# Attention step: the shift of the queries is added by TensorE in the bank, and the second scores come directly behind the turned maxima

### Which function is being tuned?

```python
Q = (decoder_input @ W_q).reshape(B, Sd, HEADS, HEAD_DIM)
K = (encoder_output @ W_k).reshape(B, Se, HEADS, HEAD_DIM)
V = (encoder_output @ W_v).reshape(B, Se, HEADS, HEAD_DIM)
scores = jnp.einsum('bqhd,bkhd->bhqk', Q, K) / jnp.sqrt(jnp.float32(HEAD_DIM))
attn = jax.nn.softmax(scores, axis=-1)
out = jnp.einsum('bhqk,bkhd->bqhd', attn, V).reshape(B, Sd, E)
return out @ W_o + b_o
```

### What does the change do?

A copy of the identity in fp32r (`identr`) is made once. In each step TensorE first multiplies it with the queries into the turning bank (`lay_queries`), as soon as the maxima of heads 0 to 2 are there, and then turns the maxima by a product with the identity that accumulates on top. ScalarE copies the sum to `qa`; `shifted` moves from VectorE to ScalarE. On TensorE `scores(m + 1, 1)` now stands before `bank7_used(m)`, and on VectorE the maxima of head 1 stand before the added attention and the normalising.

```diff
+        identr = sb("identr", [P, P], r32)
...
             act.copy(ident16[:, :], ident).then_inc(S["ident16_s"], 1)
+            act.copy(identr[:, :], ident).then_inc(S["identr_s"], 1)
...
+            def shifted(m):
+                act.wait_ge(S["mT_ps"], m + 1)
+                if m >= 2:
+                    act.wait_ge(S["s2_ps"], 2 * (m - 1))
+                act.copy(qa[:, m % 2, :], bk[turning(m)][:, 0:SEQ]).then_inc(S["qa_s"], 1)
+
             def act_group(m):
                 b, g = m // G, m % G
+                shifted(m)
...
-            def shifted(m):
-                dve.wait_ge(S["mT_ps"], m + 1)
-                if m >= 2:
-                    dve.wait_ge(S["s2_ps"], 2 * (m - 1))
-                cols = slice(m // G * SEQ, (m // G + 1) * SEQ)
-                dve.tensor_tensor(qa[:, m % 2, :], bk[turning(m)][:, 0:SEQ], plain(qst[:, m % G, cols]), ALU.add)\
-                    .then_inc(S["qa_s"], 1)
...
                 if more:
                     maxima(m + 1, 0)
-                shifted(m)
                 if m < 2:
                     weigh(UNITS - 3 + 2 * m)
+                if more:
+                    maxima(m + 1, 1)
                 if g == 0 and b >= 2:
                     add_attention(b - 2, slice(TPB * (b - 2), TPB * (b - 1)))
                 if b > 0 and g in (1, 2):
                     normalise(b - 1, g - 1)
-                if more:
-                    maxima(m + 1, 1)
...
+            def lay_queries(m):
+                pe.wait_ge(S["s1_max"], 4 * m + 3)
+                if m == 0:
+                    pe.wait_ge(S["identr_s"], 1)
+                    pe.wait_ge(S["hid_s"], HB * UNITS)
+                pe.matmul(bk[turning(m)][:, 0:SEQ], identr[:, :], qst[:, m % G, m // G * SEQ:(m // G + 1) * SEQ],
+                          start=True, stop=False)
+
             def turn_maxima(m):
                 pe.wait_ge(S["s1_max"], 4 * (m + 1))
-                if m == 0:
-                    pe.wait_ge(S["hid_s"], HB * UNITS)
                 for t in range(TPB):
-                    ins = pe.transpose(bk[turning(m)][:, t * P:(t + 1) * P], negm[:, m % 2, t, :], ident)
+                    ins = pe.matmul(bk[turning(m)][:, t * P:(t + 1) * P], negm[:, m % 2, t, :], ident,
+                                    start=False, stop=t == TPB - 1)
                 ins.then_inc(S["mT_ps"], 1)
...
             def pe_group(m):
                 more, final = m + 1 < GROUPS, m == GROUPS - 1
+                lay_queries(m)
                 turn_maxima(m)
-                bank7_used(m)
                 if more:
                     scores(m + 1, 1)
+                bank7_used(m)
```

More of the change, by code:

```diff
@@ L200, in build @@
         names = """
-          ld_x0 ld_x1 ld_ctx ld_const ld_small ld_wc ld_fk ld_bl ld_wl ld_wg ld_w12 ld_w3 ld_att stored setup ident16_s v_zero w12_hi w12_lo k_ps k_out k_hi k_lo fixed staged0 staged1 staged2 staged3 kst_s qst_s
+          ld_x0 ld_x1 ld_ctx ld_const ld_small ld_wc ld_fk ld_bl ld_wl ld_wg ld_w12 ld_w3 ld_att stored setup ident16_s identr_s v_zero w12_hi w12_lo k_ps k_out k_hi k_lo fixed staged0 staged1 staged2 staged3 kst_s qst_s
           wg_hi wg_lo v_ps v_ev bl_added stats_s var_s mean_s rstd_s ln1     ln2
```

### What did one profiled run look like?

One profiled execution on the slowest core, in us unless ns is written; L12 is line 12 of the kernel. 1 busy time (PEld: TensorE's weight loads), 2 busy tenths in 40 slices (PEclk: granted clock), 3 DMA queues, 4 the chain that ended last, 5 costly groups with the idle time before them and its releaser, 6 DMA issues.

```text
span 202.9 us, 3668 instructions
## 1 busy us (share of the span) xinstructions
PE 177.9 (88%) x1298; PEld 133.3 (66%) x1298; DVE 141.9 (70%) x413; ACT 94.0 (46%) x167; POOL 43.5 (21%) x55
## 2 busy tenths in 40 slices
PE   5699899899999999999999977997887888789861
PEld 4389599678888888988987855543554445445530
DVE  2979758768556655755555988356778887877785
ACT  2247368445322322363222253745556655665453
POOL 3723356351200000190121005200320000003310
PEclk9999999999999999999999996558799999999999
DMA  6992000011370000000230010000310000000002
GB/s 216 404 401 82 3 0 2 0 52 55 94 200 21 0 0 0 3 0 0 63 92 4 0 34 23 0 0 13 95 52 3 2 2 3 0 3 0 0 0 103
DMA packets 5105, 10.26 MB, mean 51 GB/s; under 512 B 1472, under 2 KB 2752, under 8 KB 4800
## 3 DMA queue, kind: packets, MB, share of 16 engines
q1 hardware_dynamic: 3360, 9.44, 14.3%
q10 hardware_dynamic: 1728, 0.60, 1.2%
HBM read 6.37 MB, written 0.52 MB: 34 GB/s over the span
## 4 chain that ended last, share of the span: by engine, by line
PE 68%; DVE 18%; ACT 5%; issue 5%; DMA 2%; POOL 1%; DVEq 0%; ACTq 0%
PE banks L1165 13%; PE bank L1233 8%; PE bank L981 6%; PE bank L983 5%; PE bank L982 5%; PE bank L1194 5%; DVE negm L835 5%; PE bank L1242 2%; ACT heads_out L501 2%; PE banks L982 2%; PE banks L981 2%; PE banks L983 2%; PE bank L1165 2%; DVE stats L603 2%; PE bank L989 2%
## 5 line engine op out<-in xcount | busy, mean ns | idle before, releaser
L835 DVE TENSOR_REDUCE negm<-bank 128x2 f32<-128x512 f32 x61 | 38.2, 684 | 4.9 <-PE bank L1194 4.7
L493 ACT ACTIVATE raw<-banks 128x1024 f32<-128x1024 f32 x32 | 31.0, 1021 | 22.2 <-PE banks L1219 22.0
L462 ACT ACTIVATE att<-bank 128x512 f32<-128x512 f32 x32 | 19.2, 599 | 45.9 <-PE bank L983 33.1
L1194 PE MATMUL bank<-kst,w 32*128 32x256 f32 x122 | 20.6, 338 | 7.8 <-DVE negm L835 7.8
L1194 PEld LDWEIGHTS bank<-kst,w 32*128 32x128 f32 x122 | 14.4, 205 | 14.1 <-issue 13.6
L274 POOL TENSOR_TENSOR rstd<-vpe,expo 128x4 f32<-128x4 f32 (+1 forms) x9 | 9.0, 999 | 67.9 <-DVE vpe L612 67.9
L981 PE MATMUL bank<-xT,w 128*128 128x512 f32 x48 | 20.1, 420 | 0.7 <-DVE xT L743 0.7
L1233 PE MATMUL bank<-raw,vones 128*32 128x256 f32 x256 | 19.7, 425 | 0.6 <-DVE qx L825 0.6
L1165 PEld LDWEIGHTS banks<-raw,attT 128*128 128x128 f32 x160 | 19.2, 192 | 1.2 <-issue 0.5
L814 DVE SCALAR_TENSOR_TENSOR xs<-banks,rw,xs 128x128 f32<-128x128 f32 x56 | 15.8, 344 | 5.7 <-PE banks L1165 5.6
L1165 PE MATMUL banks<-raw,attT 128*128 128x128 f32 x160 | 19.7, 276 | 0.0
(11 more groups left out here) (200 smaller groups left out, 328.7 us busy)
## 6 DMA issues: line engine op xcount, KB each, us to landing
raw<-in_w SPq DMA_DIRECT2D x1, 2048.0 KB, 9.8
raw<-kx SPq DMA_DIRECT2D x12, 128.0 KB, 2.7
raw<-qx SPq DMA_DIRECT2D x24, 64.0 KB, 2.1
raw<-in_w SPq DMA_DIRECT2D x1, 1024.0 KB, 9.2
xs<-in_x SPq DMA_DIRECT2D x2, 256.0 KB, 3.2
ctxT<-in_ctxT SPq DMA_DIRECT2D x1, 512.0 KB, 4.5
ctx<-in_ctx SPq DMA_DIRECT2D x1, 512.0 KB, 5.8
raw<-in_fixed SPq DMA_DIRECT2D x1, 512.0 KB, 3.8
```

Source lines behind the costliest of these rows:

```text
L462: act.activation(silus[:, k, :], bk[2 * k][:, :], ACT.Silu).then_inc(S["silu_s"], 1)
L493: act.activation(probs[:, m % 2, 2 * r:2 * r + 2, :, :].rearrange("p h k q -> p (h k q)"), pair[r][:, :], ACT.Exp, scale=ATT_SCALE).then_i ...
L835: dve.tensor_reduce(negm[:, m % 2, :, c0:c0 + 1].rearrange("p t c -> p (t c)"), bk[score_bank(m, r)][:, :].rearrange("p (t k) -> p t k", t ...
L1194: ins = pe.matmul(bk[score_bank(m, r)][:, t * SEQ:(t + 1) * SEQ], qst[rows, g, c0 + t * P:c0 + (t + 1) * P], kst[rows, g, c0:c0 + SEQ], st ...
```

### How fast was the old version?

| | before |
|---|---|
| median of 3 runs | 204.8 us (204.58 to 205.59) |
| the profiled execution, its own time | 204.7 us |
| its span in the trace | 202.9 us |
| granted TensorE clock, mean | 0.956 |
| TensorE (PE) busy | 177.9 us, 88% |
| VectorE (DVE) busy | 141.9 us, 70% |
| ScalarE (ACT) busy | 94.0 us, 46% |
| shifting add on VectorE (L845), 16 of them | 6.8 us, 425 ns each |
| row maxima on VectorE (L835), 61 full ones | 38.2 us, 684 ns each |

### What was expected?

The prediction took a loop between TensorE and VectorE, each waiting for the other, to bound the attention steps; 204.8 - 1.2 (full-clock steps) - 1.5 (first steps) + 1.2 (half-clock steps) = 203.3 us, range 201.6 to 205.2.

### What happened to the run time?

Faster: a run takes 3.2% less time than it did.

| | before | after |
|---|---|---|
| median of 10 runs | 205.2 us (201.99 to 207.63) | 197.24 us (196.12 to 198.65) |
| ratio, 95% interval | | 0.9683 [0.9621, 0.9745] |
| the profiled execution, its own time | 204.7 us | 195.74 us |
| its span in the trace | 202.9 us | 194.0 us |
| granted TensorE clock, mean | 0.956 | 0.989 |

Some executions fall into a slower state, and the ratio leaves them out: by it the change makes the kernel 3.2% faster. The medians of all runs differ by 8.0 us, 3.9%; 203.3 us were forecast.

The account below looks back on a forecast made before the run.

Parts of the forecast that it names:

- VectorE's loop closes in about 3.6 us: Attention steps at full clock: without the 0.42 us add and its wait, VectorE's loop closes in about 3.6 us, not 4.10.
- a step of 3.97 us, 0.13 us gained in each of nine: Full-clock attention steps: TensorE becomes the limit at about 3.97 us; 0.13 us gained in some nine steps, 1.2 us.
- 0.3 us of small gaps: Full-clock attention step: about 0.3 us of small gaps laid on top of TensorE's 3.18 + 0.2 + 0.3 us.
- The added work: TensorE per full-clock step: about 0.2 us for laying the queries, about 0.3 us more for second scores running alone.
- four steps stay at half clock and lose 0.3 us each: Four half-clock steps: extra TensorE work costs twice as much, partly regained from idle gaps; 0.3 us lost each, 1.2 us.
- 0.5 us from each of the first three steps: First steps, also weighing expert outputs on VectorE: 0.42 us less and a shorter wait give 0.5 us each, 1.5 us.
- The way to slower that was named: TensorE limits more steps, or its half-clock stretch grows by two; each step pays 0.3 to 0.5 us, 206 us; slower 0.16.
- taking one pair out of that cluster: TensorE: second scores, up to 0.47 us, no longer run beside other row tiles, about 0.3 us more per step.

### Why was the prediction right in its direction and wrong in its size?

The measured gain (205.2 to 197.24 us, 8.0 us) has two causes, of about the same size. First, TensorE's granted clock no longer falls to half in the early steps: with the shift moved to TensorE and ScalarE but the old order kept, the kernel took 200.76 us beside 205.26, 4.5 us less, with the clock held and the later steps as long as before. Second, the new order of scores and maxima ends a mutual wait of TensorE and VectorE in every step: added to that kernel, it makes the whole change and takes another 3.5 us off (200.76 to 197.24 us), with the clock held in both. Two kernels without the moved shift bear this out. Products of no use in TensorE's idle places took the kernel before from 205.26 to 201.07 us by removing nearly 14 of its 17 us at half clock, and the new order on top of them took it to 195.69 us, 1.5 us below the whole change.

- **The forecast: faster, because the scores of head 1 no longer stand behind the turned outputs, and VectorE's loop closes in about 3.6 us.** Right in its mechanism. With the order alone and the add left on VectorE, the nine steps at full clock (steps 6 to 14) took 3.48 us each in place of 3.95 us. The prediction needed both the order and the moved add for this; the order did it alone.
- **The forecast: a step of 3.97 us, 0.13 us gained in each of nine, since TensorE becomes the limit.** TensorE is the limit, but the sum failed in two terms. The 0.3 us of small gaps laid on top don't exist: TensorE is busy for 3.61 of the 3.61 us of a step. The old gaps were waits for VectorE, and they went with the loop. And the gain was counted from a step of 4.10 us, the longest of the nine; their mean was 3.95 us, so a step of 3.97 us would have gained nothing. The added work was right in its sum by luck: TensorE's busy time in a step rose from 3.13 to 3.60 us in the mean of the nine (28.14 and 32.40 us in all), 0.47 us against the forecast 0.5 us, but the order alone added 0.11 us (29.12 us in all; forecast 0.3) and the moved shift alone 0.30 us (30.84 us in all; forecast 0.2, for the laying product only). The gain was 0.35 us per step, 3.2 us over the nine steps, where 1.2 us were forecast.
- **The forecast: four steps stay at half clock and lose 0.3 us each.** This is the step that failed most. The prediction took the clock of the trace before as given, and it was not. In the kernel before TensorE was busy for 1.02 of the 2 us from 121 us on, with waits of 0.98 and 0.88 us, and the clock fell to half behind the first, as the second began; in the changed kernel it was busy for 1.81 us of these 2 us and no half clock followed. Steps 2 to 5 took 5.26 us less (22.04 to 16.78 us), where a loss of 1.2 us stood in the sum. With the moved shift alone they took 18.34 us, so 3.7 us of the 5.26 came with it and its held clock, and the other 1.6 us with the order, which the prediction did not credit there at all. The Trainium skill, "TensorE: Matmul & The Clock Gate", Part 1, says that the clock gate follows how busy TensorE has recently been. The traces agree where 16 products put into idle places removed the first stretch at half clock, for 4.2 us. They don't show what decides in every place: later the changed kernel had TensorE busy for only 0.87 of 2 us, with a wait of 1.13 us, and kept full clock.
- **The forecast: 0.5 us from each of the first three steps, for the add that leaves VectorE.** Too large. The first two steps together gave 0.28 us (0.40 us lost in the first, 0.68 us gained in the second). The moved shift alone gave the same 0.28 us there and the order alone nothing (11.01 us before, 10.73 and 11.00), so in these two steps the gain does come from the moved shift. In the steps at full clock behind them the add was worth nothing as VectorE's time: moved alone, in the old order, it left them at 3.96 us, and VectorE's idle time ahead of the normalising grew from 0.45 to 1.12 us.
- **What the moved shift did bring** is the clock. The laying product by itself isn't enough: with the new order and that product added, the clock still fell, for some 10 us less than with the order alone, and the time was 198.42 us. In the kernels whose clock held without products of no use, the add had left VectorE and TensorE's wait of 0.98 us before the scores of step 3 was gone; and their maxima were turned by products with the identity, 0.61 us of TensorE work for step 1, where those whose clock fell used transposes of 0.38 us. Neither was tried by itself, so which of the two holds the clock stays open.
- **The way to slower that was named: the half-clock stretch grows.** It did not in the changed kernel, but it can. With the order alone the half clock lasted for some 24 us, until about 146 us, and steps 3 to 5 took up to 7.41 us; that kernel still took only 201.28 us, since its nine later steps took 3.48 us each.

That the moved shift costs the steps something at full clock also shows: 3.60 us with it against 3.50 us with the order and the products of no use. The laying product is hidden when the maxima are turned by transposes (3.50 us with it too). The accumulating products that turn the maxima take 0.61 to 0.66 us where the transposes took 0.44 us, which would account for the rest; this is read from the timelines and was not isolated.

### What carries over to other kernels?

When two engines are each at some 80% and wait for each other in turn, look first for an instruction whose input is ready and that stands behind one whose input isn't; here moving it took 4.0 us off nine steps at full clock (35.55 to 31.52 us), and taking 0.42 us of work from VectorE alone shortened them by nothing (35.59 and 35.66 us). Before a half-clock stretch of a trace is put into a sum as it is, look at TensorE's idle time just ahead of it: a change that shortens those waits may remove the stretch, and a few products of no use in them are a cheap test. Then price each part by itself: the best kernel of this study, 195.69 us, has the order and the held clock and leaves the shift where it was.

### What did the runs show of the hardware that was not expected?

- The granted clock fell to half although no single wait of TensorE in the 10 us ahead of it was longer than 0.98 us: it fell between 123 and 124 us (mean 0.84 there), after that wait and as one of 0.88 us began. At half clock it then stayed for 13 us (from about 124 to 137 us), although TensorE was busy for 7.31 of the 8 us from 127 us on. With the order alone it stayed there for some 24 us, with TensorE busy for 8.00 of the 8 us from 127 us on. The other way round, the changed kernel kept full clock behind a wait of 1.13 us, with TensorE busy for 0.87 of the 2 us from 134 us on.
- An added product of 256 columns on a TensorE that shows as wholly busy lengthened the step by only 0.07 us, though the row gives 0.39 us for one of them.
- The products of the row tiles ran beside each other: fourteen of 256 columns (first and second scores) went through in the 0.76 us from 163.65 us on in the kernel before, though one of them shows as about 0.3 us:

```profile
163.65 0.39 PE L1194 MATMUL bank<-kst,w 32*128 32x256 f32 x2
163.66 0.39 PE L1219 MATMUL banks<-qa,kst 32*128 32x256 f32 x2
...
164.13 0.28 PE L1194 MATMUL bank<-kst,w 32*128 32x256 f32 x1
```

  The Trainium skill, "TensorE: Matmul & The Clock Gate", Part 3, says that small products in distinct row groups run at the same time. This trace agrees. The prediction put 0.3 us of TensorE time on taking one pair out of that cluster; with the order alone TensorE's busy time rose by 0.11 us per step.
